# TensorE's filler products: one row of zeros in place of columns of the decoded gate weights

## The edit

The fillers take their two operands from `zeros`, a tile of one partition with 512 f16 zeros that the kernel already has for clearing PSUM banks. Instead of 128 rows they contract one; number, place, columns (128 stationary, 512 moving) and type stay. VectorE's memset of the gate columns goes, and the first fillers wait for GpSimd's memset of `zeros` (the second of its three constants).

```diff
-constants_set clock_words_set blocks_ready second_blocks_ready conv_bias_ready conv_bias_projected conv_bias_taken
+constants_set blocks_ready second_blocks_ready conv_bias_ready conv_bias_projected conv_bias_taken
...
         def keep_clock(o, count):

             for _ in range(count):
-                nc.tensor.matmul(o, w_hi[0][:, F - P:F], w_hi[0][:, F - ROWS:F], start=True, stop=True)
+                nc.tensor.matmul(o, zeros[:, 0:P], zeros[:], start=True, stop=True)
...
                 def _(pe):
-                    pe.wait_ge(s["clock_words_set"], 1)
+                    pe.wait_ge(s["constants_set"], 2)
                     keep_clock(bank(0), 20)
...
-
-                    nc.vector.memset(w_hi[0][:, F - ROWS:F], 0.0).then_inc(s["clock_words_set"], 1)
```

## The program it belongs to

```python
def reference(...):
    x = L0_attn_a_x
    x = x + _L0_attn_a_ref(_layernorm(x, axis=-1), ...)
    x = x + _L0_ffn_ref(_layernorm(x, axis=-1), ...)
    x = x + _L0_attn_b_ref(_layernorm(x, axis=-1), ...)
    x = x + _L0_ffn_ref(_layernorm(x, axis=-1), ...)
    return x
```

## Where the time went without the edit

| | before |
|---|---|
| time, median of 2 runs | 277.15 us (276.44 to 277.86) |
| the profiled execution's own time | 278.46 us |
| span of its slowest core (core 3) | 276.7 us |
| spans of the 8 cores | 273.4 to 276.7 us |
| mean granted TensorE clock of the 8 cores | 0.901 to 0.913 |
| TensorE (PE) busy on core 3 | 225.6 us (82%), 1556 products |
| VectorE (DVE) busy | 183.6 us (66%) |
| ScalarE (ACT) busy | 98.0 us (35%) |
| GpSimd (POOL) busy | 40.1 us (14%) |
| fillers (the line of `keep_clock`) on TensorE | 21.3 us, 70 products |

### One profiled run, no edit

One profiled execution on the slowest core, in us unless ns is written; L12 is line 12 of the kernel. 1 busy time (PEld: TensorE's weight loads), 2 busy tenths in 40 slices (PEclk: granted clock), 3 DMA queues, 4 the chain that ended last, 5 costly groups with the idle time before them and its releaser, 6 DMA issues. The chain is left out here.

```text
span 276.7 us, 4131 instructions; the slowest of 8 cores (273.4 to 276.7 us)
## 1 busy us (share of the span) xinstructions
PE 225.6 (82%) x1556; PEld 157.8 (57%) x1556; DVE 183.6 (66%) x377; ACT 98.0 (35%) x161; POOL 40.1 (14%) x38
## 2 busy tenths in 40 slices
PE   8189999960005999999999769987999975899994
PEld 3169999940001646655666426443567763488883
DVE  1539999998976899999974666685335453233332
ACT  1046100221113453454644010644356681332330
POOL 1100000403001000000000041324237471100000
PEclk9759999997555999999999988998599999599999
DMA  5858600000921300000000000304300000000001
GB/s 106 237 184 234 203 16 2 0 2 0 81 71 47 143 0 4 0 0 2 0 1 2 0 5 2 86 20 101 54 0 3 3 3 0 1 2 0 2 0 38
DMA packets 17256, 11.46 MB, mean 41 GB/s; under 512 B 9554, under 2 KB 14802, under 8 KB 17234
## 3 DMA queue, kind: packets, MB, share of 16 engines
q1 hardware_dynamic: 16660, 10.88, 15.9%
q10 hardware_dynamic: 576, 0.32, 0.5%
HBM read 9.80 MB, written 1.38 MB: 40 GB/s over the span
## 5 line engine op out<-in xcount | busy, mean ns | idle before, releaser
L979 PE MATMUL banks<-row_memory,w_hi 128*128 128x256 f16 (+1 forms) x264 | 57.3, 328 | 0.0
L254 PE MATMUL banks<-w_hi 128*128 128x512 f16 x70 | 21.3, 449 | 30.2 <-PEq L882 25.1
L1005 PE MATMUL banks<-w_hi,arena 128*128 128x256 f16 x192 | 35.0, 273 | 0.1
L979 PEld LDWEIGHTS banks<-row_memory,w_hi 128*128 128x128 f16 x264 | 26.4, 100 | 14.5 <-ACT row_memory L932 0.9
L939 ACT ACTIVATE arena<-banks,c_ge 128x512 f32<-128x512 f32 x24 | 16.5, 688 | 45.1 <-PE banks L979 45.1
L979 PE MATMUL banks<-row_memory,w_lo 128*128 128x256 f16 (+1 forms) x132 | 32.4, 328 | 0.0
L1056 DVE TENSOR_TENSOR arena<-arena 128x512 f16<-128x512 f32 x24 | 16.6, 690 | 23.4 <-ACT arena L946 23.1
L254 PEld LDWEIGHTS banks<-w_hi 128*128 128x128 f16 x70 | 7.5, 112 | 39.8 <-issue 34.7
L647 PE MATMUL banks<-arena,con 128*128 128x128 f32 x208 | 25.0, 275 | 0.0
L1528 DVE TENSOR_REDUCE nmax<-banks 128x1 f32<-128x512 f32 (+1 forms) x32 | 16.3, 554 | 12.3 <-PE banks L1388 12.3
L647 PEld LDWEIGHTS banks<-arena,con 128*128 128x128 f32 x208 | 24.0, 192 | 0.0
(11 more groups left out here) (166 smaller groups left out, 360.2 us busy)
## 6 DMA issues: line engine op xcount, KB each, us to landing
arena<-in_b_qkv_t SPq DMA_DIRECT2D x1, 1280.0 KB, 7.2
arena<-in_gate_scale_t SPq DMA_DIRECT2D x4, 256.0 KB
arena<-in_up_scale_t SPq DMA_DIRECT2D x4, 256.0 KB
arena<-in_down_scale_t SPq DMA_DIRECT2D x4, 256.0 KB
con<-in_consts SPq DMA_DIRECT2D x1, 529.0 KB, 13.1
row_memory<-in_x SPq DMA_DIRECT2D x4, 128.0 KB, 5.0
row_memory<-in_x_rows SPq DMA_DIRECT2D x1, 512.0 KB, 12.5
scratch<-arena SPq DMA_DIRECT2D x4, 128.0 KB, 4.9
```

What stands on the lines that cost most here:

```text
L254: nc.tensor.matmul(o, w_hi[0][:, F - P:F], w_hi[0][:, F - ROWS:F], start=True, stop=True)
L979: ins = nc.tensor.matmul(o[:, g * rows:(g + 1) * rows][:, cols], w[:, c:c + P], xx[:, kt, cols], start=n == 0, stop=n == 3 * KT - 1)
L1005: ins = nc.tensor.matmul(down_tile(j), v[i % R][:, g * rows + j * P:g * rows + (j + 1) * P], w[:, c:c + D], start=False, stop=end and v is ...
```

## Expected

The prediction took the fillers to matter only through TensorE's clock and the slots they take; its loss terms sum to about 5 us on 277.15 us, giving 282 us, with a range of 276 to 288 us.

## On the chip

Change in run time: +7.5%.

The changed kernel takes 298.5 us (median of 11 runs, 297.01 to 300.41), against 277.86 us (10 runs) for the kernel before: a ratio of 1.0747, 95% interval 1.0707 to 1.0787, or 20.6 us slower. The profiled execution's spans are 291.5 to 296.1 us and its mean granted clocks 0.809 to 0.829, where before had 0.901 to 0.913. It happens on all eight cores.

What follows compares the result with a forecast made beforehand.

Steps and rivals of the forecast that it cites:

- One-row products were taken as somewhat likelier not to count: All fillers: products of one row somewhat likelier do not hold or raise TensorE's clock as the old ones did; no row shows it.
- The stated way to the other side: Whole kernel: one-row products count like the old ones, the clock's pattern stays, 277 us; within 2% was given 0.53.
- The slots keep their length and the memset is off the path: All fillers last as long at a given clock; the removed memset lay ahead of the first input, so nothing on the path shrinks.
- The 20 fillers at the start are no loss: Program start: no loss, as the clock had already fallen at 10.9 us, before the first transposes.
- First feed-forward, 1.5 to 2 us: First feed-forward: if only real products raise the clock, around 93 us, some 3 us of work run at half rate.
- Start of the second attention, 1.2 us: Second attention's start: the 8 transposes and the projection that follows both run slower, about 1.2 us.
- The heads, 1 to 2 us: Second attention's heads: an earlier clock fall than 191.8 us slows a stretch that is partly waiting, 1 to 2 us.
- Ahead of the last feed-forward, 0.5 us: Ahead of the last feed-forward: the clock fell at 236.0 us anyway, so only 0.5 us.

## Review

### Why the prediction was wrong

The main cause: a filler of one row does nothing for TensorE's clock (five of them in the heads leave the kernel at 291.19 us, none at all at 289.71), and one group of five fillers, ahead of the column scores of the second attention's head 4 (counted from 0), is what brings the clock back to 2.4 GHz for the rest of the heads. Without their 128 rows the heads run at 1.2 GHz nearly to their end. Those five alone at one row cost 13.0 us (291.19 against 278.24 us); with only those five back on 128 rows the changed kernel's 298.5 us became 283.94.

*One-row products were taken as somewhat likelier not to count.* Right, and shown: fillers with 128 rows of zeros give 277.67 us (ratio 0.999, 0.9956 to 1.0024), with one row of gate weights 299.14 (one run). The rows decide, the values do not. The stated way to the other side, an unchanged 277 us, did not come about.

*The slots keep their length and the memset is off the path.* Right: the five fillers in the heads take 2.31 us with one row and 2.34 with 128, both at the low clock (core 6), and the shortest of all last 374 ns against 376. The Trainium skill's page "TensorE: Matmul & The Clock Gate", in "Step-by-step: what each phase is for", says that a weight load takes time by its columns and not by its rows; the trace agrees, the shortest loads being 90 ns with one row and 95 with 128.

*The 20 fillers at the start are no loss.* Right: the first feed-forward's fillers start at 84.3 us after and 84.7 before, medians of the cores. (The fall that the prediction puts at 10.9 us is at 10.8: a mean clock of 0.88 in that microsecond, with 1.00 before and 0.50 behind, is a fall after three quarters of it. Nothing hangs on it.)

*First feed-forward, 1.5 to 2 us.* Too small: 3.2 us by the timelines, 3.5 by putting its eleven fillers back (283.94 to 280.41). The prediction had the clock back around 93 us; on the eight cores it came back at 92.8 to 96.4 us, where before it came back at 86.4 to 90.7. Of the 3.2 us, 1.4 lie ahead of the first gate product, in fillers and transposes (5.7 to 7.1), and 1.8 behind it (63.5 to 65.3 to the feed-forward's end).

*Start of the second attention, 1.2 us.* Too small: 2.1 us, 0.4 from the end of the feed-forward to the first projection and 1.7 from there to the four fillers ahead of the clock's fall in the heads. After, the clock stands at 0.50 there for 10 to 14 us on the eight cores; before, three cores had some 3 us of that and five had none. The prediction read one of the three.

*The heads, 1 to 2 us.* This is the step that failed: 14.2 us by the timelines. The prediction looked at where the clock falls, which it read as 191.8 us before (a mean clock of 0.83 in that microsecond makes it 191.7), and priced an earlier fall. After, the fall was no earlier, 194 us on the slowest core, and the stretch around it, from the four fillers to the five, took 12.2 us in both kernels. What the change takes away is the rise. In the kernel before, the clock is at 0.50 from 190 us (core 6) and back soon after 200 us, behind the five fillers, and the prediction put no price on that rise. It would have had to ask what raises the clock there: if nothing else did, the 32 us of heads behind it stood at risk, not the stretch in front. The kernel before without those five fillers answers it: the heads' own products leave the clock at 0.50 for some 50 us on the slowest core, with TensorE busy 4.00 of every 4 us, and the kernel takes 289.71 us. The waiting that the prediction counted on could take up only a part of the loss: behind the five fillers TensorE waits at the full clock alone, and late (from 220 us on before, it is busy 3.07 us of 4).

*Ahead of the last feed-forward, 0.5 us.* Small, as forecast: -0.1 and +0.3 us.

In sum, the direction held, and so did the assumption that one-row products do not count, which was put only as somewhat likelier. What that costs in the heads was missed: the term was 14.2 us instead of 1 to 2, because the lost rise was not in it. The terms for the first feed-forward (3.2 instead of 1.5 to 2) and for the start of the second attention (2.1 instead of 1.2) were too small, and the time left the range of 276 to 288 us by 10.5.

### What to carry to other kernels

A filler that is there for the clock has to be priced by what follows it: find each rise of the granted clock, ask which products lie behind it, and count the whole stretch up to the next rise or fall that would come about without it. A filler's values and the tile that it reads did not matter here, so a tile of zeros works as well as weights (277.67 us), but it needs rows: one row instead of 128 cost 20.6 us. Only 1 and 128 were run, so how many it takes is not shown. Five products of some 2 us can be worth 13 us, and the other 65 together were worth 5.7 (283.94 less 278.24).

### What the runs showed that was not expected

A TensorE that the profile shows busy in every microsecond can stay at 1.2 GHz. In the changed kernel the heads between 204 and 244 us show 4.00 us busy of every 4 and a granted clock of 0.50; the same products in the kernel before run at 1.00 once the five fillers have raised it, and keep it there even from 220 us on, with 3.07 us busy of 4. The Trainium skill's page "TensorE: Matmul & The Clock Gate" ("What's actually happening") has the clock set by how busy the engine has been recently. The profile's busy share is no measure of that here: 4.00 of 4 did not raise the clock, and of two groups of five fillers of equal length (2.31 and 2.34 us) only the one with 128 rows did. Which property of the heads' products keeps them from raising it was not tested.

The recorded clock is not to be trusted from the program's start to its first change. In the changed kernel it reads 1.00 there while 20 fillers take 8.71 us, 0.44 each, about as long as the five in the heads at a recorded 0.50 (2.31 us); the kernel before has 0.50 recorded between 16 and 20 us, the kernel after 1.00, and both do 11 products in the 4.00 us. The mean clock of 0.82 is therefore too high for the kernel after, and the length of equal products is the better witness.
